# The last layer norm's barrier taken per team, with additions and permutations of team one inside the gating of team two, and twelve quad buffers

### What does this kernel compute?

```python
x = x + attn_a(layernorm(x))
x = x + ffn(layernorm(x))
x = x + attn_b(layernorm(x))      # long convolution, gelu, gating, layer norm
x = x + ffn(layernorm(x))

# the end of attn_b
y = gelu(y + x * D)
y = y @ W_out + b_out
y = y[..., :H] * sigmoid(y[..., H:])
y = (y - mean(y)) / sqrt(var(y) + 1e-05) * gamma + beta

# ffn: each position s is routed to one of 8 expert matrices
idx = argmax(pe @ sign(tile_sigs).T)          # by position alone, the same for all batches
out[b, s] = W[idx[s]] @ x[b, s] + bias[idx[s]]
```

### Which lines change?

The reciprocal deviations of the gated chunks are made in two passes, one per team (`ln5`). VectorE's list alternates the addition of a chunk of team one with the gating of a chunk of team two, and TensorE's list has the permutations of team one behind the matmuls of chunks 4 to 7. ScalarE makes both copies to `x_sorted` for this ffn; VectorE made one of the two before. The deviations of the last norm are made once for all chunks instead of chunk by chunk. GpSimd's bias additions are in one loop with its scaling. The PSUM banks of permutations and quads are assigned anew, and the second ffn's quads have 12 buffers of their own instead of 4 that go round.

```diff
--- before.py
+++ after.py
@@ -77,7 +77,7 @@
 
 E_STEP = 5
 W_STEP = CHUNKS + 4 - QUADS // 2
-W2_STEP = CHUNKS - 1
+HEAD = CHUNKS // TEAMS
 
 
 class Count:
@@ -167,6 +167,10 @@
         states = take(2 * S).rearrange("p (k n) -> p k n", k=2)
         glu_t = xs
         xf = take(2 * COLS).rearrange("p (k q d) -> p k q d", k=2, q=TILES)
+        quad_space = [y_quad[:, k, :, :] for k in range(4)] + [
+            v.rearrange("p (k o) -> p k o", k=QUAD) for v in (h[:, 0].rearrange("p q d -> p (q d)"), h[:, 1].rearrange("p q d -> p (q d)"),
+                                                              ek[:, 0], ek[:, 1], wkv.rearrange("p k n -> p (k n)"), states.rearrange("p k n -> p (k n)"),
+                                                              xf[:, 0].rearrange("p q d -> p (q d)"), xf[:, 1].rearrange("p q d -> p (q d)"))]
         brow = sb("brow", [2 * POS + 1, 2, 2 * D], BF16)
         brest = sb("brest", [2 * POS + 1, 2, 2 * D])
         bpart = sb("bpart", [2 * POS + 1, 2, 2 * D], BF16)
@@ -216,7 +220,7 @@
                  "setup_tr setup_evac setup_mm w_centered w_tr w_evac kv_set gate_set routed ranks_done sorted_set bias_tr bias_mm biases_set ws_loaded "
                  "ln1_stats ln1_rstd ln1_nmr h_ready mixed ln2_stats ln2_rstd ln2_nmr n1_ready tr1 evac1 kv_done exp_ready "
                  "wkv_done states_ready out1_done x1_done "
-                 "lnf_stats lnf_rstd xf_ready biased permuted0 permuted1 sorted_act sorted_dve "
+                 "lnf_stats lnf_rstd xf_ready biased permuted0 permuted1 sorted0 sorted1 "
                  "quad_done quad_act quad_dve x2_done x4_done "
                  "act_modes powers_ready e_tr table_done taps_mm taps_evac taps_split taps_zero taps_stored "
                  "ln4_stats ln4_rstd ln4_nmr squares_ready n4_ready u_hi_done u_ready beta_added conv_half summed gelu_done "
@@ -225,11 +229,24 @@
         s = {n: sem(n) for n in names}
         toep_loaded = [sem(f"toep_loaded{i}") for i in range(TSLOTS)]
         quad_stored = [sem(f"quad_stored{i}") for i in range(4)]
+        quad2_stored = [sem(f"quad2_stored{i}") for i in range(TEAMS * QUADS)]
 
         def quad_blocks(n):
 
             k = n % QUADS
             return range(QUAD * k, min(QUAD * k + QUAD, BLOCKS))
+
+        def store_signal(n):
+
+            return quad_stored[n % 4] if n < TEAMS * QUADS else quad2_stored[n - TEAMS * QUADS]
+
+        def quad_buffer(n):
+
+            return quad_space[n % 4 if n < TEAMS * QUADS else n - TEAMS * QUADS]
+
+        def buffer_reused(n):
+
+            return 4 <= n < TEAMS * QUADS + 4
 
         def stores_of_slot(r, n):
 
@@ -249,7 +266,13 @@
 
         def permute_bank(n, e):
 
-            return bank[1 + e if n >= CHUNKS and n % 2 else 5 + e]
+            if n < CHUNKS:
+                return bank[5 + e]
+            return bank[e if n >= CHUNKS + HEAD - 1 and n % 2 else 2 + e]
+
+        def quad_bank(n):
+
+            return bank[(7, 3)[n % 2] if n < TEAMS * QUADS else 4 + n % 2]
 
         block = ctx.enter_context(nc.Block())
 
@@ -283,7 +306,7 @@
                 sp.wait_ge(s[("quad_act", "quad_dve")[n % 2]], n // 2 + 1)
                 blocks = quad_blocks(n)
                 dst = bass.AP(y_dram[n // (TEAMS * QUADS)][n // QUADS % TEAMS], blocks[0] * P * D, [[D, P], [P * D, len(blocks)], [1, D]])
-                sp.dma_start(dst, y_quad[:, n % 4, 0:len(blocks), :]).then_inc(quad_stored[n % 4], 16)
+                sp.dma_start(dst, quad_buffer(n)[:, 0:len(blocks), :]).then_inc(store_signal(n), 16)
 
             def load_toeplitz(g):
 
@@ -391,20 +414,20 @@
                     i = nc.scalar.activation(xf[:, n % 2, q, :], X[:, n, q, :], ACT.Copy, scale=rstd[2][:, n, q:q + 1])
                 i.then_inc(s["xf_ready"], 1)
 
-            def sort_evac(n):
-
-                act.wait_ge(s["permuted0"], n + 1)
-                b = PAIR * (n % CHUNKS)
+            def sort_evac(n, e=0):
+
+                act.wait_ge(s[f"permuted{e}"], n + 1)
+                b = PAIR * (n % CHUNKS) + e
                 nc.scalar.copy(x_sorted[:, b // TEAM, :, :, b % TEAM].rearrange("p k s -> p (k s)"),
-                               permute_bank(n, 0)[:, 0:SLOTS]).then_inc(s["sorted_act"], 1)
+                               permute_bank(n, e)[:, 0:SLOTS]).then_inc(s[f"sorted{e}"], 1)
 
             def quad_evac(n):
                 act.wait_ge(s["quad_done"], n + 1)
-                if n >= 4:
+                if buffer_reused(n):
                     act.wait_ge(quad_stored[n % 4], 16 * (n // 4))
                 blocks = quad_blocks(n)
-                nc.scalar.copy(y_quad[:, n % 4, 0:len(blocks), :].rearrange("p k o -> p (k o)"),
-                               bank[7][:, 0:len(blocks) * D]).then_inc(s["quad_act"], 1)
+                nc.scalar.copy(quad_buffer(n)[:, 0:len(blocks), :].rearrange("p k o -> p (k o)"),
+                               quad_bank(n)[:, 0:len(blocks) * D]).then_inc(s["quad_act"], 1)
 
             act.wait_ge(s["kv_set"], 3)
             def table_evac(k):
@@ -485,9 +508,20 @@
                 nc.scalar.activation(z[:, :, :, HALF * n:HALF * n + HALF].rearrange("p b f h -> p f b h"),
                                      conv_sum[:, n % 4, :, :].rearrange("p (f b) h -> p f b h", f=HALVES),
                                      ACT.Gelu_apprx_tanh, scale=1.0 / KSCALE).then_inc(s["gelu_done"], 1)
+            def ln5(part):
+
+                nc.scalar.preload_act_table_set("natural_log_exp_and_others")
+                act.wait_ge(s["ln5_stats"], HEAD * (part + 1))
+                r, v = (a[:, HEAD * part:HEAD * (part + 1)] for a in (rstd[4], mv[4]))
+                link(nc.scalar.activation(r, v[:, :, :, 1], ACT.Ln, bias=eps4))
+                nc.scalar.activation(r, r, ACT.Exp, scale=-0.5).then_inc(s["ln5_rstd"], 1)
+
             for i in range(CHUNKS + 1):
                 if i < CHUNKS:
                     evacuate("tr5", "evac5", "w_done", i, back_to_front=True)
+                if i == HEAD + 1:
+                    ln5(0)
+                    nc.scalar.preload_act_table_set("gelu_apprx_tanh_and_others")
                 if i >= 1:
                     c = i - 1
                     act.wait_ge(s["w_done"], c + 1)
@@ -498,18 +532,19 @@
                                                  bank[4 + 2 * (c % 2) + k][:, :].rearrange("p (q o) -> p q o", q=2)[:, :, D:2 * D],
                                                  ACT.Tanh, scale=0.5)
                     j.then_inc(s["glu_tanh"], 1)
-
-            nc.scalar.preload_act_table_set("natural_log_exp_and_others")
-            act.wait_ge(s["ln5_stats"], CHUNKS)
-            link(nc.scalar.activation(rstd[4][:, :, :], mv[4][:, :, :, 1], ACT.Ln, bias=eps4))
-            nc.scalar.activation(rstd[4][:, :, :], rstd[4][:, :, :], ACT.Exp, scale=-0.5).then_inc(s["ln5_rstd"], 1)
-            for i in range(CHUNKS + 3):
-                if i < CHUNKS:
-                    make_rstd(6, i, "lnf_stats", "lnf_rstd", CHUNKS + i)
-                if 0 <= i - 3 < CHUNKS:
-                    sort_evac(CHUNKS + i - 3)
-                if W2_STEP <= i < W2_STEP + QUADS // 2:
-                    quad_evac(TEAMS * QUADS + 2 * (i - W2_STEP))
+                    if HEAD < c < CHUNKS - 1:
+                        sort_evac(c + HEAD - 1, 0)
+                        sort_evac(c + HEAD - 1, 1)
+
+            ln5(1)
+            for k in range(HEAD + 2):
+                sort_evac(CHUNKS + HEAD - 2 + k, 0)
+                sort_evac(CHUNKS + HEAD - 2 + k, 1)
+                if 2 <= k < 2 + QUADS // 2:
+                    quad_evac(TEAMS * QUADS + 2 * (k - 2))
+            act.wait_ge(s["lnf_stats"], 2 * CHUNKS)
+            link(nc.scalar.activation(rstd[5][:, :, :], mv[5][:, :, :, 1], ACT.Ln, bias=eps1))
+            nc.scalar.activation(rstd[5][:, :, :], rstd[5][:, :, :], ACT.Exp, scale=-0.5).then_inc(s["lnf_rstd"], CHUNKS)
             for n in range(3 * QUADS, 4 * QUADS, 2):
                 quad_evac(n)
 
@@ -584,8 +619,12 @@
 
             def bring_back(w, g):
 
-                for r in range(4):
-                    pool.wait_ge(quad_stored[r], 16 * stores_of_slot(r, (w * TEAMS + g + 1) * QUADS))
+                if w == 0:
+                    for r in range(4):
+                        pool.wait_ge(quad_stored[r], 16 * stores_of_slot(r, (g + 1) * QUADS))
+                else:
+                    for m in range(g * QUADS, (g + 1) * QUADS):
+                        pool.wait_ge(quad2_stored[m], 16)
                 for f in range(HALVES):
                     nc.gpsimd.indirect_dma_start(
                         out=y_pos[w][:, f, g * TEAM:(g + 1) * TEAM, :].rearrange("p b d -> p (b d)"), out_offset=None,
@@ -610,14 +649,15 @@
                 pool.wait_ge(s["n4_ready"], c + 1)
                 tt(X[:, c, :, :], X[:, c, :, :], bet[:, :].unsqueeze(1).to_broadcast([P, TILES, D]), ALU.add).then_inc(s["beta_added"], 1)
             pool.wait_ge(s["taps_stored"], 16)
```

(91 more changed lines are left out.)

### What does the profiler show before the change?

The page is one execution under the profiler, slowest core; times in us unless marked ns, Lnnn a source line. Parts: engine busy times, 40 slices in busy tenths (PEclk is TensorE's granted clock), DMA queues, the critical chain, the costliest instruction groups (busy, mean ns, idle before and its releaser), DMA issues.

```text
span 322.2 us, 4283 instructions
## 1 busy us (share of the span) xinstructions
PE 188.5 (59%) x1336; PEld 144.0 (45%) x1336; DVE 206.0 (64%) x708; ACT 133.2 (41%) x335; POOL 106.2 (33%) x116
## 2 busy tenths in 40 slices
PE   0213307496485889999100009999899666998200
PEld 0212104243243557989100009999788433577100
DVE  0687989899996666535185966323147799932335
ACT  2524333853837987322064791121224513343000
POOL 7032407569515511101133540000028832433040
PEclk9999999997667899898855555555579968999755
DMA  7920012110000000224997995900000000034984
GB/s 140 297 37 0 0 50 59 57 34 0 0 0 3 1 0 2 67 67 106 306 435 292 421 427 229 376 18 2 2 0 1 0 0 0 1 92 138 276 244 147
DMA packets 30869, 34.87 MB, mean 108 GB/s; under 512 B 3944, under 2 KB 28656, under 8 KB 29824
## 3 DMA queue, kind: packets, MB, share of 16 engines
q1 hardware_dynamic: 28752, 30.22, 28.4%
q0 software_dynamic: 1376, 4.26, 4.6%
q10 hardware_dynamic: 720, 0.13, 0.2%
HBM read 24.78 MB, written 8.32 MB: 103 GB/s over the span
## 4 chain that ended last, share of the span: by engine, by line
PE 37%; DVE 29%; ACT 14%; DMA 12%; issue 5%; POOL 1%; SPq 1%; DVEq 0%; POOLq 0%; ACTq 0%
PE bank L984 7%; DMA y_dram<-y_quad 6%; PE bank L998 5%; DVE stat L700 5%; PE bank L1097 5%; PE bank L1122 5%; PE bank L1026 3%; DMA z<-y_dram,slot_i 3%; ACT xn L366 3%; ACT shared L366 3%; PE bank L1098 2%; PE bank L1099 2%; DVE mv L703 2%; DMA shared<-in_L_ffn_W 2%; DVE X L926 2%
## 5 line engine op out<-in xcount | busy, mean ns | idle before, releaser
L1097 PE MATMUL bank<-x_sorted,toep 128*128 128x64 f16 x96 | 26.3, 287 | 38.9 <-DVE x_sorted L896 38.9
L583 POOL TENSOR_TENSOR X<-X,bias_nat 128x512 f32<-128x512 f32 x16 | 21.6, 1350 | 38.1 <-PE bank L984 22.2
L360 ACT ACTIVATE rstd<-mv,col 128x4 f32<-128x4 f32 x40 | 11.7, 293 | 53.7 <-DVE mv L703 53.6
L1097 PEld LDWEIGHTS bank<-x_sorted,toep 128*128 128x128 f16 x96 | 14.7, 153 | 39.1 <-DVE x_sorted L896 39.1
L984 PE MATMUL bank<-perm,X 128*128 128x368 f32 x64 | 24.2, 537 | 9.1 <-issue 6.2
L700 DVE BATCH_NORM_STATS2 stat<-X 128x6 f32<-128x128 f32 x128 | 27.8, 278 | 0.8
L984 PE MATMUL bank<-perm,shared 128*128 128x368 f32 x64 | 26.9, 575 | 0.0
L998 PE MATMUL bank<-w_sorted,x_sorted 128*128 128x128 f32 x184 | 25.8, 302 | 1.6 <-DVE x_sorted L778 1.4
L998 PEld LDWEIGHTS bank<-w_sorted,x_sorted 128*128 128x128 f32 x184 | 24.7, 213 | 3.4 <-ACT x_sorted L398 1.6
L906 DVE TENSOR_REDUCE xn<-bank 128x256 f32<-128x512 f32 x16 | 11.1, 692 | 22.0 <-PE bank L1100 22.0
L617 POOL TENSOR_TENSOR z<-z,mv 128x512 f32<-128x512 f32 x8 | 8.3, 1042 | 48.4 <-DVE mv L703 48.4
(11 more groups left out here) (202 smaller groups left out, 558.7 us busy)
## 6 DMA issues: line engine op xcount, KB each, us to landing
toep<-tap_dram SPq DMA_DIRECT2D x6, 2048.0 KB, 10.0
y_dram<-y_quad SPq DMA_DIRECT2D x20, 256.0 KB, 2.6
shared<-tap_dram SPq DMA_DIRECT2D x2, 2048.0 KB, 18.5
X<-in_L_attn_a_x SPq DMA_DIRECT2D x8, 256.0 KB, 5.4
out_y<-X SPq DMA_DIRECT2D x8, 256.0 KB, 2.4
w_sorted<-wT SPq DMA_DIRECT2D x23, 64.0 KB, 1.8
y_dram<-y_quad SPq DMA_DIRECT2D x4, 192.0 KB, 3.4
shared<-in_L_ffn_W SPq DMA_DIRECT2D x1, 512.0 KB, 6.1
```

The lines of the kernel that those rows point to most:

```text
L360: link(nc.scalar.activation(r, mv[which - 1][:, c, :, 1], ACT.Ln, bias=eps1))
L583: tt(xv, xv, bias_nat[:, :, :].unsqueeze(1).to_broadcast([P, PAIR, HALVES, D]), ALU.add).then_inc(s["biased"], 1)
L1097: mm(o, near[:, :, 0], u, start=True, stop=False)
```

### How long did it take before?

| what | value |
|---|---|
| median of 3 runs | 324.59 us (323.73 to 326.09) |
| the profiled execution | 324.03 us, span 322.2 us |
| gating of chunks 0 to 7, VectorE (timeline) | 237.33 to 257.37 us, one chunk every 2.60 us |
| permutations start, TensorE (timeline) | 260.78 us |
| first quads, TensorE (timeline) | 282.45 us |
| second team's quads, TensorE (timeline) | 294.11 to 299.92 us |
| last quad evacuated (timeline) | 302.25 us |
| last store to DRAM before the second gather (chain) | 302.28 us, lasting 4.41 us |
| additions after the second gather (timeline) | from 315.21 us |
| granted clock of TensorE, 248:256, 256:264, 264:272, 272:280, 280:288 us | 1.00, 0.59, 0.93, 0.85, 1.00 |

### What did the forecast say?

It took TensorE's waits for ScalarE's copies to bound the woven stage (6.7 us steps), team two's quads coming about 2 us later; the sum was 324.6 + 0.2 - 1 - 1.3 = 322.5 us, range 318.5 to 327.

### What happened to the run time?

New time over old: 1.014, so slower.

The changed kernel takes 328.23 us (median of 4, 327.74 to 328.98) against 324.58 us: ratio 1.014, 95% interval 1.0088 to 1.0192. It is slower by 1.4%, outside the forecast range. The profiled execution has a span of 326.1 us against 322.2 us.

A forecast was written before the change was run, and what follows sets the result against it.

The forecast's parts named there:

- what sets the woven step: Team one's additions inside team two's gating: ScalarE emptying permuted banks holds TensorE, giving steps of 6.7 us instead of 2.6.
- the contention: Woven stage: VectorE's addition stretches from 1.11 to 2.66 us when GpSimd multiplies beside it.
- the second barrier's result: Team two's deviations after the gating: ready at 272.9 us, 35.6 us behind the gating's start.
- the clock behind the pause: TensorE after idling: half clock for several permutations, named only for the slower case of 328 us; nothing in the sum.
- the way to the slower side: Rival: frequent idling halves TensorE's clock and VectorE's stretches come on the path, 328 us; slower by over 1% had 0.14.
- The early barrier: Before the first permutation: costs ScalarE two table loads of 1.28 us; permutation one waits for the first addition, near 250.5.
- a single pair of banks: Woven stage: with one pair, emptied by ScalarE after the next tanh, permutations two and three each hold TensorE some 1.6 us.
- an evacuation that stands behind two copies: Team one's quads: quad 14 needs a bank emptied only after permutation 12's copies, a new wait of about 1.5 us.
- The tail: From team two's quads to the end: last evacuation's wait gone, last store and second gather's issue shorter; 4.0 us off.
- the last evacuation's wait: End of team two's quads: twelve buffers remove its 2.82 us wait, so it ends near 302.5 against 302.3.
- a shorter last store: Tail: team one's gather runs ahead of team two's stores, shortening the last store (4.4 us) by about 1 us.
- the second gather's first issue: Tail, on GpSimd: falls from 2.44 us towards the other gathers' 0.95 us, 1.3 us off the sum.

### Why the forecast failed

The forecast was 322.5 us (318.5 to 327); measured were 328.23 us.

**Main cause.** In the stage where team one's additions run inside team two's gating, VectorE's four small additions of a chunk took 3.99 us beside three GpSimd operations, against 1.11 us alone. VectorE was busy without a pause and set a step of 7.18 us; the stretch from the gating's first product to team two's quads grew from 56.8 to 63.6 us. With GpSimd's scaling made to wait for the addition, and nothing else changed, the additions took 1.11 us, that stretch was 59.6 us, and the time fell from 328.23 to 325.03 us. Nearly tied with it was the order of ScalarE's list: copies of a permuted chunk behind the next tanh. Moving the copies ahead gave 326.52 us alone, but both edits together gave a stretch of 54.5 us and a time of 320.45 us, 1.2% faster than the kernel before. So the weaving did have a gain to give; the two limits took it and more.

**The step that failed: what sets the woven step.** The forecast named the contention and its size from a row (2.66 us beside two GpSimd operations), but put the limit at TensorE waiting for ScalarE, 6.7 us a step, and treated VectorE's stretch as off the path. In the changed kernel GpSimd's bias addition joins its two scalings, so three operations stand beside the addition, not two, and it takes 3.99 us. VectorE's list of a step is then 3.99 + 0.87 + 0.38 for the addition and its statistics and 0.72 + 0.87 + 0.38 for the gating and its own: 7.2 us with no gap, above TensorE's 6.9 us. With the forecast's 2.66 us the same list takes 5.9 us and fits inside the 6.7 us: the path hung on the price of the third operation. The forecast had the second barrier's result 35.6 us behind the gating's start; it came after 38.4 us.

The Trainium skill, "SBUF — State Buffer", section "Who interferes with whom", states that a VectorE instruction with two SBUF inputs contends with a GpSimd instruction that reads SBUF, that the port pair they share is an exclusive lock, and that the order of issue decides who is blocked. The trace agrees: of four additions, whose inputs `z` and `X` both lie in SBUF, the one issued before GpSimd's first operation took 0.32 us, and the other three took 1.13, 1.42 and 1.35 us beside GpSimd's 1.06, 1.27 and 1.31 us. The gating product, which reads one input from PSUM, stayed at 0.71 to 0.75 us in all runs, also where GpSimd worked beside it (0.75 us at 240.15 us in the kernel before).

**A term that the sum put at nothing: the clock behind the pause.** TensorE stands 4.03 us behind the second barrier, waiting for four copies. The quads and the permutation behind it took 3.76 and 3.57 us where full speed gives 1.95 and 2.64 us; the granted clock over those 7.1 us was 0.62. The forecast spoke of this only as the way to the slower side. There it named both what came, the half clock and VectorE's stretches on the path, with 328 us, and gave a slower kernel a chance of 0.14. With matmuls added in the pauses whose results nobody reads, the clock stayed at 1.00 and the stretch from the gating to team two's quads was 2.7 us shorter, but the kernel was still 1.1% slower than before (0.3 to 1.9%). It is a second cause, not the main one. The row itself:

```profile
277.12:284.24 7.12, 7.12 (x24) 5.35 (x24) 4.84 (x23) 0.83 (x1) 0.19 (x1) 0.62 0.00 0
```

(The stretch in us; busy us and instructions of PE, PEld, DVE, ACT and POOL; granted clock of TensorE; DMA share; GB/s.)

**Steps that held.** The early barrier delays the first permutation: the first addition was done 13.0 us behind the gating's start (248.8 us), as forecast (13.2 us). Each permutation with a single pair of banks waited for ScalarE: 1.55 us measured, 1.6 us forecast. Team one's quads wait for an evacuation that stands behind two copies: 1.43 us measured, 1.5 us forecast. Putting this evacuation ahead of the copies, in the kernel with both edits, brought 320.45 us (ratio 0.988) down to 316.49 us (ratio 0.979), each beside the kernel before on its own chip, and the stretch to team two's quads from 54.5 to 51.2 us.

**The tail: right in direction, too large.** The tail is the part from team two's quads to the end. The forecast took 4.0 us off it: 1.7 us for the last evacuation's wait, 1 us for a shorter last store, 1.3 us for the second gather's first issue. Measured were 1.3 us. The last evacuation did lose its wait: it ends 6.4 us behind the start of team two's quads instead of 8.1 us. But the store behind it lasted 5.62 us (before: 4.41 us), so it landed after 12.1 us instead of 12.6 us, and only half a microsecond was kept. The chain of the changed kernel:

```profile
305.16 0.57 DVE shared L826
...
305.75 5.62 DMA y_dram<-shared
...
312.14 1.64 POOL toep L629
...
314.08 4.97 DMA toep<-y_dram,slot_i
```

Team one's gather did not run ahead of team two's stores: its issue is at 300.94 us, 1.6 us behind the start of team two's quads (before: 2.3 us). In the kernel that took 316.49 us, where it is issued 0.5 us behind that start, the last store still took 5.41 us. The six kernels with twelve buffers made for the experiments all had a last store of 5.4 to 6.3 us. That the store is slow because it shares the DMA engines with the gather was not tried by itself.

The second gather's first issue fell from 2.44 to 1.64 us, not to 0.95 us. In each of the eight traces this issue ended 0.8 us after VectorE's last addition of team one's gathered rows, and its length went with what was left of these additions when it began: 2.44 us with 1.6 us left (before), 1.64 us with 0.8 us left (changed), 0.93 us with 0.1 us left (the kernel of 316.49 us). So its length followed VectorE's work beside it; that VectorE holds it up is what these times suggest, and no run changes one of the two alone. The 4.97 us from the second gather's issue to its data stayed (before: 4.99 us). With the twelve buffers alone the kernel before gained 0.4% (0.02 to 0.7%).

**In sum.** Against the kernel before: +6.8 us from the gating's first product to team two's quads, -1.3 us in the tail, and 1.6 us less ahead of the gating. That last part lies before anything the change touches in time and differed between runs by up to 1.9 us, so it is counted as scatter between executions.

Against the forecast, the first of these stretches was put at 58.7 us and took 63.6: 2.4 us of the miss stand ahead of team one's first quads (the woven step), 2.5 us behind them (the clock; 19.7 us were forecast from there, 22.2 measured). The tail gave 2.7 us less than forecast. The 1.6 us of scatter hid part of this, so the three errors are of similar size, though only the first two made the kernel slower than the one before.

### What carries over to other kernels?

When work moves beside other work, write each engine's list for one step with durations taken from a place where the same neighbours run, and count how many of them will stand there: the engine that was "off the path" may take over. Where VectorE instructions with both inputs in SBUF stand beside GpSimd operations, as the additions do here, let GpSimd's operations wait for them, if VectorE is full and GpSimd has slack. When two limits are within a few per cent, fix both before judging either: here the single edits gave 3.2 and 1.7 us, and both gave 7.8 us.

### What was not expected of the hardware?

- Short VectorE instructions and long GpSimd ones took turns. Four additions that take about 0.28 us each when alone did not wait once for the GpSimd work in front, but once for each GpSimd operation: the first took 0.32 us, the other three 1.13, 1.42 and 1.35 us, 3.99 us together. GpSimd paid almost nothing (1.31 against 1.27 us).
- A pause of TensorE was followed by work at a low granted clock in some places and not in others, and the length of that one pause did not tell which. In the changed kernel the first permutation took 4.22 us behind a 3.39 us pause (granted clock 0.64), the quads 3.76 us behind 4.03 us (0.50), and permutations behind pauses of 1.4 to 1.6 us took 2.71 to 2.74 us (1.00). With GpSimd's scaling held back, 4.43 us followed a pause of only 2.02 us (0.61); with the copies moved ahead, 2.74 us followed a pause of 2.27 us (1.00).
- The last quad was evacuated 1.7 us sooner behind the start of its team's quads, and its store then lasted 1.2 us longer; in the kernel with both edits it lasted 5.83 us as well.
- The second gather's first issue on GpSimd lasted 0.93 to 2.48 us in the eight traces, always until 0.8 us after VectorE's last addition beside it.
